# Linear stage of a two-layer model: the read-out of the next batch is made in the middle of a batch, GpSimd takes a power ahead of its scatters, ScalarE scales in parts

**Trace summary.** One profiled execution on the slowest core, in us unless ns is written; L12 is line 12 of the kernel. 1 busy time (PEld: TensorE's weight loads), 2 busy tenths in 40 slices (PEclk: granted clock), 3 DMA queues, 4 the chain that ended last, 5 costly groups with the idle time before them and its releaser, 6 DMA issues.

```text
span 959.5 us, 35381 instructions
## 1 busy us (share of the span) xinstructions
PE 754.6 (79%) x11802; PEld 599.9 (63%) x11816; DVE 652.1 (68%) x1923; ACT 518.9 (54%) x1290; POOL 523.7 (55%) x538
## 2 busy tenths in 40 slices
PE   3889889789988209999999994787887299999900
PEld 0556566566666107999989993454565199999800
DVE  5357687487777606777777874787885377777666
ACT  2455566456565206776677662655532177777623
POOL 2022368476567664777777674156756444444533
PEclk9999999899999659999999997888888599999955
DMA  7011122121222134444444443333211343222153
GB/s 208 23 47 36 42 64 66 40 79 56 67 64 69 59 119 103 106 104 103 112 104 118 110 111 100 131 103 96 86 38 45 91 66 68 60 58 56 47 182 88
DMA packets 136238, 79.73 MB, mean 83 GB/s; under 512 B 104402, under 2 KB 116857, under 8 KB 136144
## 3 DMA queue, kind: packets, MB, share of 16 engines
q1 hardware_dynamic: 122256, 51.76, 22.3%
q0 software_dynamic: 13312, 25.31, 8.3%
q10 hardware_dynamic: 576, 1.34, 0.5%
HBM read 33.12 MB, written 32.63 MB: 69 GB/s over the span
## 4 chain that ended last, share of the span: by engine, by line
PE 58%; DVE 18%; issue 8%; POOL 7%; ACT 3%; DMA 3%; SPq 2%; DVEq 0%; POOLq 0%; ACTq 0%
PE avbank L1746 8%; PE proj L1746 8%; POOL xs L659 5%; PE avbank L1599 4%; PE s L1725 3%; PE s L1727 3%; PE s L1726 3%; PE t L1727 3%; PE t L1725 3%; PE t L1726 3%; PE t L1586 2%; DVE nm L808 2%; DVE rden L828 2%; PE s L1549 2%; DVE yf L1056 2%
## 5 line engine op out<-in xcount | busy, mean ns | idle before, releaser
L718 POOL DMA_INDIRECT yt<-ysb,to_now x224 | 234.7, 1048 | 154.4 <-ACT ysb L1350 82.7
L659 POOL DMA_INDIRECT xs<-x1p,sidx x192 | 190.0, 990 | 135.9 <-ACT prob L1269 54.9
L948 DVE CAST h_hi<-act_out 128x512 bf16<-128x512 f32 x152 | 64.8, 427 | 70.7 <-ACT act_out L1365 62.1
L949 DVE TENSOR_TENSOR h_lo<-act_out,h_hi 128x512 bf16<-128x512 f32 x152 | 105.5, 694 | 5.2
L1269 ACT ACTIVATE prob<-t 128x384 f32<-128x384 f32 (+1 forms) x160 | 73.1, 510 | 42.7 <-PE t L1586 42.6
L1806 PE MATMUL proj<-cb 128*128 128x512 bf16 x164 | 43.7, 414 | 49.6 <-DMA xs<-x1p,sidx 33.9
L1746 PE MATMUL avbank<-w_hi,h_hi 128*128 x448 | 80.8, 220 | 1.6 <-DVE h_lo L949 1.5
L1746 PE MATMUL proj<-w_hi,h_hi 128*128 x448 | 80.8, 220 | 0.6 <-DVE h_lo L964 0.5
L1725 PE MATMUL s<-xt,w_hi 128*128 128x256 bf16 x296 | 80.7, 273 | 0.0
L1727 PE MATMUL t<-xt,w_lo 128*128 128x256 bf16 x296 | 80.7, 273 | 0.0
L1725 PE MATMUL t<-xt,w_hi 128*128 128x256 bf16 x296 | 80.7, 273 | 0.0
(11 more groups left out here) (235 smaller groups left out, 2074.2 us busy)
## 6 DMA issues: line engine op xcount, KB each, us to landing
w_raw<-w_all SPq DMA_DIRECT2D x59, 256.0 KB
gat<-yt SPq DMA_DIRECT2D x7, 1024.0 KB, 5.2
gat<-yt SPq DMA_DIRECT2D x10, 512.0 KB, 4.6
yt<-ysb,to_now POOLq DMA_INDIRECT x224
xs<-tail_rows SPq DMA_DIRECT2D x24, 129.0 KB, 2.4
xs<-x1p,sidx POOLq DMA_INDIRECT x192, 2.8
out<-ow SPq DMA_DIRECT2D x8, 256.0 KB, 2.3
xt<-xs SPq DMA_TRANSPOSE x112
```

The source lines that it names most:

```text
L659: pool.indirect_dma_start(out=xs[n][:, :], out_offset=bass.IndirectOffsetOnAxis(sidx[:, par, at:at + 1], 0), in_=x1p[:, par, t, k, :], in_ ...
L718: pool.indirect_dma_start(out=yt[n][:, :], out_offset=bass.IndirectOffsetOnAxis(to_now[:, u, s:s + 1], 0), in_=ysb[:, u, s, :], in_offset= ...
L948: ch.link(dve.tensor_copy(h_hi[:, par, c, :], act_out[:, par, c, :]))
L949: dve.tensor_tensor(h_lo[:, par, c, :], act_out[:, par, c, :], h_hi[:, par, c, :], ALU.subtract).then_inc(split_done[n], 1)
```

**Timings so far.**

| what | us |
|---|---|
| median of 3 runs | 962.27 |
| lowest and highest of them | 959.61, 963.18 |
| the profiled execution, its own time | 961.31 |
| its span (first to last instruction) | 959.5 |
| mean granted clock of TensorE, as a share of the full one | 0.909 |

**Task.**

```python
# x: [8, 512, 128], the sum of the second block's output and its input, normalised
v = x @ W_write.T                                # written values
for each row t:                                  # a scan in chunks of 64 rows
    read[t] = sum over s < t of gamma**(t-1-s) * dot(x[t], x[s-1]) * v[s]
x = layernorm(x + x + alpha * (read @ W_read.T)) # third block, with its own residual

logits = x @ Wr                                  # fourth block: 8 experts, top 2
w, e = softmax of the two largest logits, their experts
out = sum over the 2 of w * (silu(x @ Wg[e]) * (x @ Wu[e])) @ Wd[e] / sqrt(12)
```

**Patch.** On each of four engines the body of batch b is put in another order, and one set of 16 filler matmuls goes.

- VectorE: `y3` and its mean and variance are no longer the first thing in a body. They are a function `reads_in(b)`, called for batch b+1 after `mark` of batch b (for batch 0 ahead of the loop). A body begins with `x2w` of b+1 and then `x1f` of b. `y_stats` comes directly behind `add_up`, and the decay comes ahead of the logits.
- TensorE: the read-out of b+1 (`reads`) comes behind the logits of b, inside the body of b. The transposes of `x2w` come ahead of those of `x1f`, the scores and the values of b+1 ahead of the logits. The fillers are 8 per body, at its end, where there were 16 and 3.
- ScalarE: the scaling of batch b+3 is in three parts: tile 0 first in the body, tiles 1 and 2 behind `high_rows`, tile 3 behind `keep`. `x_t` is copied ahead of `x_tl`; `route` and `spread` are last.
- GpSimd: the power of batch b comes ahead of all 8 scatters of batch b-1, of which 3 come ahead of `low_rows`, 2 behind it, and 3 behind the power for batch b+2. No scatter of b is issued in the body of b but in the last one.

```diff
--- before.py
+++ after.py
@@ -677,8 +677,6 @@
                 pool.wait_ge(var3_ready, b + 1)
                 pool.tensor_tensor(rstd3[:, :], ve3[:, :], nhalf, ALU.pow).then_inc(rstd3_ready, 1)
 
-            FIRST = 3
-
             def send_of(par, places):
                 for at in places:
                     scatter(1, par, at // K1, (at % K1,))
@@ -687,16 +685,19 @@
 
                 rstd_of_y3(b)
                 if prev:
-                    send_of(1 - par, range(FIRST, 2 * FIRST))
+                    pool.wait_ge(slots_ready[1], b)
+                    pool.wait_ge(x1_spread, B + b)
+                    apart(pool)
+                    send_of(1 - par, range(0, 3))
                 low_rows(1, b, par)
                 if prev:
-                    send_of(1 - par, range(2 * FIRST, T * K1))
-                pool.wait_ge(slots_ready[1], b + 1)
-                pool.wait_ge(x1_spread, B + b + 1)
-                apart(pool)
-                send_of(par, range(FIRST if nxt else T * K1))
+                    send_of(1 - par, range(3, 5))
                 if nxt2:
                     rstd_of_y(B + b + 3)
+                if prev:
+                    send_of(1 - par, range(5, T * K1))
+                if not nxt:
+                    send(1, b, par)
 
             def final_scales(b):
 
@@ -1007,7 +1008,7 @@
                 dve.tensor_tensor(w1_lo[:, bass.ds(at, CH)], w_raw[:, par, :], w1_hi[:, bass.ds(at, CH)],
                                   ALU.subtract).then_inc(lo_done, 1)
 
-            def linear_body(b, i, par, prev, nxt, nxt2):
+            def reads_in(b):
 
                 dve.wait_ge(reads_ready, b + 1)
                 dve.scalar_tensor_tensor(out=y3[:, :, :].rearrange("p t d -> p (t d)"),
@@ -1015,6 +1016,11 @@
                                          in1=r_bank[:, :], op0=ALU.mult, op1=ALU.add).then_inc(y3_ready, 1)
                 dve.wait_ge(y3_ready, b + 1)
                 stats(lambda t: y3[:, t, :], stat3, mv3, ve3, var3_ready)
+
+            def linear_body(b, i, par, prev, nxt, nxt2):
+
+                if nxt:
+                    x2_apply(b + 1)
                 if prev == 2:
                     dve.wait_ge(scattered1[par], 16 * T * K1 * i)
                 if not prev:
@@ -1026,22 +1032,21 @@
                     ins = dve.tensor_scalar(x1f[:, t, :], y3[:, t, :], mv3[:, t, 0:1], rstd3[:, t:t + 1],
                                             ALU.subtract, ALU.mult)
                 ins.then_inc(x1_ready, 1)
-                if nxt:
-                    x2_apply(b + 1)
                 if nxt2:
                     pair_up(b + 2, par)
                     add_up(b + 2, par)
+                    y_stats()
+                if nxt:
+                    for e in range(T):
+                        decay_of(b + 1, e)
                 take_logits(1, b)
                 choose(1)
                 mark(1)
                 if nxt:
-                    for e in range(T):
-                        decay_of(b + 1, e)
+                    reads_in(b + 1)
                 weigh(1, b)
                 take_ranks(1, b, rank_ps)
                 place(1, b, par)
-                if nxt2:
-                    y_stats()
                 late_weights(b, par)
 
             def final_sums(b):
@@ -1219,6 +1224,7 @@
             y_stats()
             for e in range(T):
                 decay_of(0, e)
+            reads_in(0)
             over_attention(dve, linear_body, ch, DVE_STEPS_1)
             tile_table(1)
             expert_tiles(1)
@@ -1395,14 +1401,18 @@
                 more = over_tiles(act, n, group, head=2)
                 take_out(RING * more + RING - 1, RING - 1, more)
 
-            def scale_results(b, at, use):
+            def scale_rows(b, at, use, ts):
 
                 act.wait_ge(gathered[0][at], 16 * use + 16 * at)
-                for t in range(T):
+                for t in ts:
                     for k in range(K0):
                         ins = nc.scalar.activation(gat0[:, at, t, k, :], gat0[:, at, t, k, :], ACT.Identity,
                                                    scale=wres[:, bass.ds(b * T + t, 1), k:k + 1].rearrange("p a k -> p (a k)"))
-                ins.then_inc(weighted_in, 1)
+                if T - 1 in ts:
+                    ins.then_inc(weighted_in, 1)
+
+            def scale_results(b, at, use):
+                scale_rows(b, at, use, range(T))
 
             def keep_x2_turned(b):
                 act.wait_ge(x2_turned, b + 1)
@@ -1418,19 +1428,24 @@
                     act.wait_ge(raw_in[par], 16 * (CHUNKS_0 // 2 + i + 1))
                     nc.scalar.copy(w1_hi[:, bass.ds((GROUPS_0 + b) * CH, CH)], w_raw[:, par, :]).then_inc(hi_done, 1)
 
+                def scale(*ts):
+                    if nxt2 == 2:
+                        scale_rows(b + 3, 1 - par, i + 2 if par else i + 1, ts)
+
+                scale(0)
+                if nxt:
+                    keep_x2_turned(b + 1)
                 act.wait_ge(x1_turned, B + b + 1)
                 nc.scalar.copy(x1_tl[:, :], xbank[:, :]).then_inc(x1_copied, 1)
-                if nxt:
-                    keep_x2_turned(b + 1)
                 high_rows(1, b, i, par)
+                scale(1, 2)
                 high_weights()
-                spread(1, b, par)
-                route(1, b)
-                keep(b)
                 if nxt:
                     keep_values(b + 1)
-                if nxt2 == 2:
-                    scale_results(b + 3, 1 - par, i + 2 if par else i + 1)
+                keep(b)
+                scale(3)
+                route(1, b)
+                spread(1, b, par)
 
 
             prep(0)
@@ -1811,7 +1826,7 @@
                                     start=True, stop=True)
                 ins.then_inc(vv_ready, 1)
 
-            def linear_body(b, i, par, nxt, nxt2):
+            def reads(b):
                 pe.wait_ge(vv_copied, b + 1)
                 for c in range(T):
                     pe.wait_ge(decayed, T * b + c + 1)
@@ -1819,22 +1834,24 @@
                         ins = pe.matmul(r_bank[:, c * P:(c + 1) * P], pm[e][:, (c - e) * P:(c - e + 1) * P],
                                         vv[:, e, :], start=e == 0, stop=e == c)
                 ins.then_inc(reads_ready, 1)
-                keep_busy(16)
+
+            def linear_body(b, i, par, nxt, nxt2):
+
+                if nxt:
+                    turn_x2(b + 1)
                 pe.wait_ge(rank_used[1], b)
                 turn_x1(1, b, xbank)
                 if nxt:
-                    turn_x2(b + 1)
+                    pe.wait_ge(x2_copied, b + 2)
+                    for e in range(T):
+                        write_scores(b + 1, e)
+                    write_values(b + 1)
                 logits(1, b, rt_lg)
                 if nxt:
-                    pe.wait_ge(x2_copied, b + 2)
-                    write_scores(b + 1, 0)
-                if nxt:
-                    for e in range(1, T):
-                        write_scores(b + 1, e)
+                    reads(b + 1)
                 ranks(1, b, rank_ps)
                 if nxt:
-                    write_values(b + 1)
-                    keep_busy(3)
+                    keep_busy(8)
 
             turn(0)
             pe.wait_ge(xn_ready, 1)
@@ -1869,6 +1886,7 @@
             for e in range(T):
                 write_scores(0, e)
             write_values(0)
+            reads(0)
             over_batches(pe, linear_body)
             tile_table(1)
             expert_tiles(1)
```

**Estimate beforehand.** Bound: the loop of slots, 3 scatters, two powers, x1f and VectorE's chain, 17.94 us per batch. Period 17.2 gains 3.7, the stage's end leaves 1.9, plus 0.3 at the first batch: 962.27 becomes 960.0, range 952.5 to 967.5.

**After the run.** The kernel now needs 0.67% less time.

| what | before | after |
|---|---|---|
| median of 11 runs each, in turn on one chip | 962.79 | 955.30 |
| ratio after to before, 95% interval | | 0.9933 (0.9913 to 0.9953) |
| the profiled execution, its own time | 961.31 | 955.18 |
| its span | 959.5 | 953.2 |
| mean granted clock of TensorE | 0.909 | 0.886 |

The kernel became 0.67% faster. The forecast was 960.0 against a median before of 962.27: the direction and the range held, but the gain was taken at 2.3 and is 6.1 between the two profiled executions, 6.4 by the ratio and 7.5 between the medians. One of the eleven executions of the changed kernel took 1291.89 at a mean granted clock of 0.55, and the ratios here leave such slow ones out.

What follows compares the result with a forecast made beforehand.

Steps and rivals of the forecast that it cites:

- The wait for the power: VectorE ahead of x1f, each linear-stage batch: 1.9 to 2.1 us waiting for GpSimd's power goes; 1.4 at the logits comes.
- The period of 17.2: Linear stage, x1f to x1f per batch: 17.2 us where it was 17.94; five of them give 3.7.
- The end gives 1.8 back: End of the linear stage, GpSimd: scatters of batch 6 stand ahead of batch 7's; the gain shrinks from 3.7 to 1.9.
- The first batch: Start of the linear stage: x1f of batch 1 may come 0.3 us earlier, added to the gain.
- 8 fillers in place of 19 as a reason for the half clock: TensorE, each batch: with 8 fillers it idles about 4 us instead of 2.53, clock taken as half when scores begin.
- Rival A: TensorE's clock stays full or is back before the scores: period 15.47, time 950; chance 0.08.
- Rival B: TensorE's clock comes back too late or not until the read-out: period 19.2 to 21.75, time 972 to 987; chance 0.14.
- Rivals C and D: C: ScalarE's scaling or late scatters hold the scores, 966, chance 0.05. D: the power wait stays, 962, chance 0.03.
- The likeliest case: Whole kernel: time changes by no more than 0.5%, about 4.8 us, either way; chance 0.58.
- the main case: Half clock when scores begin, returning 4.03 later: 960.0, from 957.1 to 965.3, one microsecond added at both ends; chance 0.70.

Runs made afterwards that it cites:

- the kernel with the power alone: Kernel before with only GpSimd's reordering: power of b, all 8 scatters of b-1, then power for b+2; 961.65 and 960.68, ratio 0.9955 both times.

**Why the prediction was right, and where its sizes were off.**

**The wait for the power goes, and one at the logits takes its place.** Right in kind: the waits stand where they were forecast, 1.4 at the logits and 0.3 at `y3`. In the batch shown they measure 1.14 and 0.23, but that is one of the longest. At the logits the five batches between `x1f` of 1 and of 6 have 1.37, none, 0.52, 0.78 and 1.14, and at `y3` three of them have 0.18 to 0.25. The logits' copy in the first four:

```profile
642.54 0.19 DVE L838 COPY lg<-xbank 128x32 f32<-128x32 f32 x1 [1.37 <-PE xbank L1704]
658.26 0.18 DVE L838 COPY lg<-xbank 128x32 f32<-128x32 f32 x1
674.19 0.19 DVE L838 COPY lg<-xbank 128x32 f32<-128x32 f32 x1 [0.52 <-PE xbank L1704]
690.76 0.19 DVE L838 COPY lg<-xbank 128x32 f32<-128x32 f32 x1 [0.78 <-PE xbank L1704]
```

So the two waits are 0.89 a batch on the mean where 1.7 was forecast, and that difference is the whole 0.8 by which the period came out shorter: VectorE's own list, 15.5 in the forecast, is 16.40 less 0.89, or 15.51. Putting the power back brought a wait of 3.5 back and cost some 28 us (984.91 against 956.98 on the same chip, without fillers).

**The period of 17.2** is the term that was off, by those waits: 16.40 measured, and that is 4.0 of the 4.9 us by which the way's gain (7.1) exceeded the forecast (2.2). The batch shown has the return of the clock that the prediction assumed (4.03), so the parts can be compared one by one. The scores start 3.17 after `x2w`, not 3.5; the logits reach VectorE at 9.27, not 9.8; from there to the next `x2w` it is 7.54 against 7.4. Together 16.81. The assumed starts and the price of the last half-clock work were rounded up, which makes 0.53; what follows the logits came out 0.14 longer. The rest is the clock: it came back 3.30 after the first score matmul on the mean, not 4.03, which by the prediction's own 0.46 per microsecond is 0.34 a batch. That value was the mean of six returns of the kernel before, which ran from 2.97 to 5.96; after, they ran from 1.30 to 4.26. The number of fillers, 8 or none, is not the reason. The rows show how the spread arises. After the change the clock came back at 640.64, then 13.68 later at 654.32, and from there each time 17.04 to 17.08 later, while `x1f` follows `x1f` in 15.7 to 16.8. So each return falls later in its body than the last, from 1.30 to 4.20. Why the one at 654.32 came so early was not tried and stays open. It is not the chance of one trace: the middle part is 82.0 to 82.3 in all five traces of the changed kernel and its near variants.

**The end gives 1.8 back.** It gives 1.17: 27.13 from `x1f` to the last batch's first scatter instead of 27.8, mostly because the first scatter of batch 6 came 15.7 after `x1f` and not 16.2. That the scatters of batches 6 and 7 run on without a gap was right. **The first batch** gave 0.60 and not 0.3.

**8 fillers in place of 19 as a reason for the half clock**: the clock was half in each batch, as said, but the run without any fillers changed nothing, so 0 and 8 have the same effect, and 24 have another.

**Rival A's price was wrong too.** "Clock full, so 15.47 and 950" was tried three ways. 950 is a ratio of 0.987; measured were 0.9930, 0.9885 and 0.9918, and 0.9898, and per batch 16.8, 16.0 and 15.7. With the clock full, a second gap on TensorE, or GpSimd's work beside VectorE's, takes part of it back. The prediction took VectorE's list as a fixed length; it depends on what GpSimd does beside it. **Rival B** (clock back too late) did not occur in the changed kernel; its shape, a read-out at half clock, appeared with 24 fillers. **Rivals C and D** did not occur: the scaling in one piece gives the same way, and `x1f` waits for nothing.

The likeliest case was a change within 0.5%; it was a little more, on the side to which 0.19 of the main case had been given, and by its mechanism. But 955.30 lies just below the lower end of the main case by itself (957.1, less 1 for the estimates): the range from 952.5 held because it made room for rival A, which did not occur. That the number fell inside is in part luck; the gain was nearly three times the forecast one.

**What to carry to other kernels.**

When an engine makes a small result that another waits for, put it ahead of the long queued work on that engine, and then read which wait ends last: here the first step gave roughly half to three quarters of the gain, and the rest of the reordering was worth something only with it. Don't price "the clock stays full" or "the wait goes" at the other engine's own list as if that had a fixed length: a freed engine starts its work at new moments and meets new partners. Filler matmuls helped here only where they closed both gaps, and ahead of needed work they are a queue of their own: six of them with the clock still half over the scores cost 5 us of the stage.

**What the runs showed of the hardware.**

- VectorE and GpSimd stopped one another, by who started first: an add of 0.69 took 1.53 to 1.70 beside `low_rows`, a tensor_scalar on 4 columns 1.23 instead of 0.17 (once, with the order too close to tell), and `low_rows` 1.69 instead of 1.15 when the add came first. Moving one GpSimd instruction by two scatters was worth 2.1 us of the stage when the clock was full.
- TensorE's clock fell to 0.51 in the read-out behind an idle 1.63 that came behind 8-column matmuls, though it had been full from 636.93 to 660.30; the same 20 matmuls took 4.00 instead of 2.49.
- The way of the changed kernel and its near variants was 129.1 to 129.5 in five traces, that of the kernel with the power alone 129.1 and 133.1 in two. What makes the one steadier was not tried.
- The start of the stage moved by up to 8 us between traces whose code ahead of it is the same. I tried nothing on it, and it stays open.
